# The weighted sum of V in the 64-wide attention layer: two fp16 parts of each operand, or both operands in fp32

### What does this kernel compute?

```python
def _L1_cond_ref(x, t, ...):
    b, n, d = x.shape                    # b = 4, n = 512, d = 256, H = 16, HD = 64
    h = _ln(x, ln1_g, ln1_b) + shift
    qkv = (h @ Wqkv.T).reshape(b, n, 3, H, HD)
    q = _ln(qkv[:, :, 0].transpose(0, 2, 1, 3), qn_g, qn_b)
    k = _ln(qkv[:, :, 1].transpose(0, 2, 1, 3), kn_g, kn_b)
    v = qkv[:, :, 2].transpose(0, 2, 1, 3)
    scores = jnp.einsum('bhnd,bhmd->bhnm', q, k) / jnp.sqrt(jnp.float32(HD))
    attn = jax.nn.softmax(scores, axis=-1)
    o = jnp.einsum('bhnm,bhmd->bhnd', attn, v)
    o = o.transpose(0, 2, 1, 3).reshape(b, n, H * HD)
    x = x + o @ Wout.T
    ...
```

### What does the change do?

In the wide layer's `weigh`, the stationary operand is the fp32 tile of `m_PT` itself and the moving one V in fp32 (`m_VF`, with the column of ones): one fp32 matmul where four fp16 ones stood. The remainders of the probabilities, the fp16 parts of V, one of ScalarE's two copies of V and their semaphores are gone. `m_VF` and `m_OT` get memory of their own. `WPB` is 3, as `PB` is; the other layers are untouched.

```diff
-                m.VP = sb("m_VP", [P, 2, TT, WH, WVW], F16, within=s1)
+                m.VF = sb("m_VF", [P, TT, WH, WVW], within=s1)
...
-                m.PT = sb("m_PT", [P, PB, TT * T], within=s1)
-                m.PL = sb("m_PL", [P, PB, TT * T], F16, within=s1)
+                m.PT = sb("m_PT", [P, WPB, TT * T], within=s1)
+                m.OT = sb("m_OT", [P, WC, T], within=s1)
...
-                m.VF = m.PT[:, 0, :].rearrange("p (t h d) -> p t h d", h=WH, d=WD)
-
-                m.OT = m.PL[:, 0:2, :].rearrange("p a n -> p (a n)").bitcast(F32).rearrange("p (c t) -> p c t", t=T)
...
-            pool.tensor_tensor(m.VP[:, 1, t, :, 0:WD], m.VF[:, t, :, :], m.VP[:, 0, t, :, 0:WD], ALU.subtract)\
-                .then_inc(L.s_vp, 1)
...
-                pool.wait_ge(L.s_ops, 1 + i * HEADS + j * WH + min(WH, h + AHEAD + 1))
-                wide_low_parts(pool, g, L, i, j, h, LOW_POOL, L.s_lo_pool)
...
-def wide_low_parts(eng, g, L, i, j, h, slots, s_ready):
-    n = g.m
-    for s in slots:
-        if h >= PB:
-            eng.wait_ge(L.s_pv_done, i * HEADS + j * WH + h - PB + 1)
-        eng.wait_ge(L.s_b_free, i * HEADS * TT + (j * WH + h) * TT + s + 1)
-        b0, wd = L.b_base[s], L.b_width[s]
-        eng.tensor_tensor(n.PL[:, h % PB, b0:b0 + wd], n.PT[:, h % PB, b0:b0 + wd],
-                          high(n.PT, h)[:, b0:b0 + wd], ALU.subtract).then_inc(s_ready, 1)
...
-            act.copy(m.VP[:, 0, t, :, 0:WD], v).then_inc(L.s_vf, 1)
-            act.copy(m.VF[:, t, :, :], v).then_inc(L.s_vf, 1)
+            act.copy(m.VF[:, t, :, 0:WD], v).then_inc(L.s_vf, 1)
...
-                wide_low_parts(dve, g, L, i, j, h, LOW_DVE, L.s_lo_dve)
...
                     pe.wait_ge(L.s_o_free, k + 1)
-                    pe.wait_ge(L.s_lo_dve, len(LOW_DVE) * (k + 1))
-                    pe.wait_ge(L.s_lo_pool, 1 + len(LOW_POOL) * (k + 1))
+                    pe.wait_ge(L.s_b_free, (k + 1) * TT)
                 for t in tiles_now:
                     for s in range(TT):
                         a = s * T + t * P
-                        for part, weights in enumerate((high(m.PT, h), m.PL[:, h % PB, :])):
-                            for v in (0, 1):
-                                mm = pe.matmul(PS[:, 6, t * WVW:(t + 1) * WVW], weights[:, a:a + P],
-                                               m.VP[:, v, s, h, :], start=s + part + v == 0,
-                                               stop=(s, part, v) == (TT - 1, 1, 1))
+                        mm = pe.matmul(PS[:, 6, t * WVW:(t + 1) * WVW], m.PT[:, h % WPB, a:a + P],
+                                       m.VF[:, s, h, :], start=s == 0, stop=s == TT - 1)
```

More of the change, by code:

```diff
@@ L177, in wide_semaphores @@
     L.s_vf = sem("w_vf")
-    L.s_vp = sem("w_vp")
     L.s_tq_full = sem("w_tq_full")
@@ L190, in wide_semaphores @@
     L.s_b_free = sem("w_b_free")
-    L.s_lo_dve = sem("w_lo_dve")
-    L.s_lo_pool = sem("w_lo_pool")
     L.s_pv_done = sem("w_pv_done")
@@ L1150 @@
 BITS = 30
-LOW_DVE, LOW_POOL = (0,), (1, 2, 3)
+WPB = 3
 OT_BANKS = (0, 1, 2, 6)
@@ L1221, in wide_pool @@
         pool.wait_ge(L.s_ones, 3 + odd)
[L1222 to L1230, removed]
-            pool.tensor_tensor(m.VP[:, 1, t, :, 0:WD], m.VF[:, t, :, :], m.VP[:, 0, t, :, 0:WD], ALU.subtract)\
-                .then_inc(L.s_vp, 1)
+    pool.memset(m.VF[:, :, :, WD], 1.0).then_inc(L.s_ones, 1)
+    pool.wait_ge(L.s_ones, 5)
     def remainder(i, j, h):
         k, own = i * HEADS + j * WH + h, OWN[h % 2]
-        pool.wait_ge(L.s_lo_pool, 1 + len(LOW_POOL) * (i * HEADS + j * WH + max(0, h - AHEAD)))
         pool.wait_ge(L.s_ops, 1 + k)
@@ L1242, in prepare @@
     def prepare(i, j):
-        values(i, j)
         for h in (0, 1):
@@ L1298, in squares @@
             if t == 0:
-                act.wait_ge(L.s_ones, 6)
+                act.wait_ge(L.s_ones, 5)
                 act.wait_ge(L.s_pv_done, k * WH // TT)
-                act.wait_ge(L.s_vp, k)
-            act.copy(m.VP[:, 0, t, :, 0:WD], v).then_inc(L.s_vf, 1)
-            act.copy(m.VF[:, t, :, :], v).then_inc(L.s_vf, 1)
+            act.copy(m.VF[:, t, :, 0:WD], v).then_inc(L.s_vf, 1)
     def operand(i, j, p):
@@ L1337, in body @@
                 for s in range(TT):
-                    if h >= PB:
-                        act.wait_ge(L.s_pv_done, i * HEADS + j * WH + h - PB + 1)
+                    if h >= WPB:
+                        act.wait_ge(L.s_pv_done, i * HEADS + j * WH + h - WPB + 1)
                     act.wait_ge(L.s_b_full, i * HEADS * TT + (j * WH + h) * TT + s + 1)
-                    act.activation(m.PT[:, h % PB, s * T:(s + 1) * T], PS[:, 2 + s % 2, :], ACT.Exp,
+                    act.activation(m.PT[:, h % WPB, s * T:(s + 1) * T], PS[:, 2 + s % 2, :], ACT.Exp,
                                    scale=L.scale).then_inc(L.s_b_free, 1)
@@ L1385, in wide_vector @@
     dve.sem_inc(L.s_o_free, 1)
-    for s in (L.s_resid, L.s_lo_pool, L.s_ops, L.s_hi2):
+    for s in (L.s_resid, L.s_ops, L.s_hi2):
         dve.sem_inc(s, 1)
@@ L1438, in prepare @@
             first_parts(i, j, h)
-    dve.wait_ge(L.s_ones, 6)
+    dve.wait_ge(L.s_ones, 5)
     prepare(0, 0)
@@ L1530, in project @@
                 pe.wait_ge(L.s_qkn, 2 * (k - 1))
-                pe.wait_ge(L.s_vf, 2 * (k - 1))
+                pe.wait_ge(L.s_vf, k - 1)
             for a in range(3):
@@ L1543, in turn_heads @@
             pe.wait_ge(L.s_qkn, 2 * (i * 2 * TT + j * TT + TT))
-            pe.wait_ge(L.s_vf, 2 * (i * 2 * TT + j * TT + TT))
+            pe.wait_ge(L.s_vf, i * 2 * TT + j * TT + TT)
         for a in (0, 1):
@@ L1622, in weigh @@
                         a = s * T + t * P
-                        for part, weights in enumerate((high(m.PT, h), m.PL[:, h % PB, :])):
-                            for v in (0, 1):
-                                mm = pe.matmul(PS[:, 6, t * WVW:(t + 1) * WVW], weights[:, a:a + P],
-                                               m.VP[:, v, s, h, :], start=s + part + v == 0,
-                                               stop=(s, part, v) == (TT - 1, 1, 1))
+                        mm = pe.matmul(PS[:, 6, t * WVW:(t + 1) * WVW], m.PT[:, h % WPB, a:a + P],
+                                       m.VF[:, s, h, :], start=s == 0, stop=s == TT - 1)
                 if TT - 1 in tiles_now:
                     mm.then_inc(L.s_pv_done, 1)
-            pe.wait_ge(L.s_vp, i * 2 * TT + j * TT + TT)
+            pe.wait_ge(L.s_vf, i * 2 * TT + j * TT + TT)
             pe.wait_ge(L.s_resid, 1 + i * 4 + j * 2)
-            pe.wait_ge(L.s_ones, 6)
+            pe.wait_ge(L.s_ones, 5)
             first_scores(0, range(TT))
@@ L1670, in body @@
             pe.wait_ge(L.s_qkn, 2 * (ni * 2 * TT + nj * TT + TT - 1))
-            pe.wait_ge(L.s_vf, 2 * (ni * 2 * TT + nj * TT + TT - 1))
+            pe.wait_ge(L.s_vf, ni * 2 * TT + nj * TT + TT - 1)
             turn_outputs(i, j)
```

### What does the profiler show before the change?

How to read it: one execution, slowest core, us unless ns; L and a number is a source line. 1 busy time by engine, 2 the same in 40 slices (tenths; PEclk the granted TensorE clock), 3 DMA queues, 4 the chain that set the end, 5 groups by cost and what they waited for, 6 DMA issues and landing times.

```text
span 3003.7 us, 46653 instructions
## 1 busy us (share of the span) xinstructions
PE 2169.7 (72%) x16433; PEld 1366.3 (45%) x16433; DVE 1897.4 (63%) x4245; ACT 915.5 (30%) x1281; POOL 1002.6 (33%) x786
## 2 busy tenths in 40 slices
PE   3677776877587687687687379277877787777876
PEld 2243443434254354354345367154545555454554
DVE  3775758594867867867865442275764747575662
ACT  0332324241333333333334022032322323232331
POOL 2342435152334334334334032233322323342431
PEclk7576676867798898898899589657668587887887
DMA  6104040601000000000000233514135060404220
GB/s 151 29 26 40 1 64 1 109 1 65 22 1 1 9 1 1 9 1 1 8 1 10 78 122 103 94 42 63 30 33 71 3 109 2 64 14 51 36 29 28
DMA packets 74060, 114.60 MB, mean 38 GB/s; under 512 B 5356, under 2 KB 67180, under 8 KB 69752
## 3 DMA queue, kind: packets, MB, share of 16 engines
q1 hardware_dynamic: 70776, 107.56, 19.0%
q0 software_dynamic: 3072, 4.20, 0.7%
HBM read 86.54 MB, written 25.19 MB: 37 GB/s over the span
## 4 chain that ended last, share of the span: by engine, by line
PE 31%; issue 25%; DVE 22%; DMA 8%; POOL 7%; ACT 4%; SPq 3%; DVEq 0%; POOLq 0%; ACTq 0%
DMA KS<-parts 7%; PE PS L1535 4%; POOL PL L949 4%; PE PS L1625 3%; DVE NEG L857 3%; SPq L593 3%; DVE m_NEG L1454 2%; PE PS L1015 2%; PE PS L1947 2%; PE PS L1958 2%; DVE m_QS L1432 2%; POOL QKP L656 2%; PE PS L980 2%; PE PS L1589 2%; PE PS L1043 2%
## 5 line engine op out<-in xcount | busy, mean ns | idle before, releaser
L949 POOL TENSOR_TENSOR PL<-PT 128x512 f16<-128x512 f32 (+2 forms) x320 | 416.7, 1308 | 865.8 <-ACT PT L741 848.8
L857 DVE TENSOR_REDUCE NEG<-PS 128x1 f32<-128x512 f32 (+4 forms) x640 | 369.0, 605 | 206.1 <-PE PS L1015 143.4
L1015 PE MATMUL PS<-KS,QS 96*128 96x512 bf16 (+3 forms) x768 | 315.2, 455 | 238.1 <-DMA KS<-parts 109.6
L741 ACT ACTIVATE PT<-PS 128x1024 f32<-128x1024 f32 (+1 forms) x320 | 285.3, 895 | 405.6 <-PE PS L1043 271.3
L1043 PE MATMUL PS<-QS,KS 98*128 98x512 bf16 (+3 forms) x768 | 272.8, 457 | 57.1 <-ACT QS L732 56.3
L1275 POOL TENSOR_TENSOR m_PL<-m_PT 128x512 f16<-128x512 f32 x192 | 207.5, 1091 | 140.5 <-ACT m_PT L1341 136.1
L1015 PEld LDWEIGHTS PS<-KS,QS 96*128 96x128 bf16 x768 | 81.4, 115 | 347.1 <-DVE NEG L857 169.6
L1589 PE MATMUL PS<-m_KS,m_QS 128*128 128x512 f16 x256 | 122.4, 491 | 160.2 <-DVE m_NEG L1454 129.3
L732 ACT COPY QS<-PS 2x1024 bf16<-2x1024 bf16 x96 | 96.4, 1004 | 414.3 <-PE PS L1029 412.9
L911 DVE TENSOR_TENSOR TMP<-PS,G 128x512 f32<-128x512 f32 x48 | 33.2, 692 | 298.3 <-PE PS L1132 239.9
L1341 ACT ACTIVATE m_PT<-PS 128x512 f32<-128x512 f32 x256 | 150.3, 597 | 224.2 <-PE PS L1610 222.5
(11 more groups left out here) (228 smaller groups left out, 4345.7 us busy)
## 6 DMA issues: line engine op xcount, KB each, us to landing
parts<-QKP SPq DMA_DIRECT2D x36, 512.0 KB, 2.9
QS<-parts SPq DMA_DIRECT2D x72, 256.0 KB, 12.6
KS<-parts SPq DMA_DIRECT2D x72, 256.0 KB, 17.2
e_W<-in_w_fc1e SPq DMA_DIRECT2D x8, 1024.0 KB, 4.8
e_W<-in_w_fc2e SPq DMA_DIRECT2D x8, 1024.0 KB, 6.9
w_fc<-in_fc SPq DMA_DIRECT2D x6, 1024.0 KB, 13.4
w_ada<-in_ada SPq DMA_DIRECT2D x3, 1536.0 KB, 7.8
G<-gates SPq DMA_DIRECT2D x3, 1024.0 KB, 4.7
```

The costliest lines, as they stand in the source:

```text
L741: act.activation(n.PT[:, h % PB, b0:b0 + wd], PS[:, bank:bank + 2, :].rearrange("p a b -> p (a b)")[:, 0:wd], ACT.Exp, scale=L.scale).then ...
L857: dve.tensor_reduce(n.NEG[:, j, t0:t0 + nt], PS[:, k % 2, 0:nt * keys].rearrange("p (a b) -> p a b", b=keys), AX.X, ALU.max, negate=True). ...
L949: eng.tensor_tensor(n.PL[:, h % PB, c0:c1], n.PT[:, h % PB, c0:c1], high(n.PT, h)[:, c0:c1], ALU.subtract)\
L1015: mm = pe.matmul(PS[:, k % 2, col:col + nk], n.QS[0:KROWS, h, t * P:(t + 1) * P], n.KS[0:KROWS, h, k0:k0 + nk], start=True, stop=not L.causal)
```

### How long did it take before?

| | |
|---|---|
| median of three runs | 2998.51 us (2998.01 to 2999.78) |
| the profiled execution's span | 3003.7 us |
| busy in the span: TensorE / its weight loads | 2169.7 us (72%) / 1366.3 us (45%) |
| busy: VectorE / ScalarE / GpSimd | 1897.4 us (63%) / 915.5 us (30%) / 1002.6 us (33%) |
| wide layer's attention, from 810 to 1640 us: TensorE / VectorE / ScalarE / GpSimd busy | 618.2 / 602.2 / 303.9 / 305.6 of 830 us |
| granted TensorE clock there | 0.90 of full speed |

### What was expected?

In the wide layer's attention TensorE and VectorE, both near full, take turns. Longer sums +70, collision -20, VectorE's remainders -23 and copies -5 made +22 us; a lean higher gave 3028 us, range 2980 to 3085 us.

### Did it help?

The edit cost 2.6% of the run time.

The changed kernel took 3076.77 us (median of 4 runs, 3075.62 to 3080.72) against 2999.15 us of the kernel before on the same chip: a ratio of 1.0256, 95% interval 1.0242 to 1.0271. It is 77.6 us slower. That lies inside the range given; the forecast, 3028 us, stood 29 us above the time before.

What follows compares the result with a forecast made beforehand.

Steps and rivals of the forecast that it cites:

- the price of an fp32 instruction: Wide layer's weighted sum: estimated 0.107 us per fp32 instruction at full clock, from 8-column matmuls at clock 0.50.
- the direction: Whole kernel: the change makes it slower, given a chance of 0.71.
- the rival that stayed away: Weighted sum: fp32 load does not overlap with the 65 moving columns, about 3120 us; no separate chance given.
- the way to 2975 us: First five heads of each half: VectorE alone paces, hiding longer sums; about 45 us show; no separate chance given.
- how much of the longer sums shows: Wide layer's attention: three quarters of TensorE's added 95 us shows, +70 us.
- the saved work: Wide layer's attention: removed remainders and copies, with the collision gone, give back 48 us.
- a collision with GpSimd: VectorE's copy at L1433 is slowed by GpSimd's remainders; removing them returns about 20 us.
- VectorE's remainders: Wide layer's attention: half of VectorE's removed 46.8 us counts, 23 us, since TensorE's turns take their place.
- ScalarE's copies: Wide layer's attention: of 19.6 us of removed copies, 5 us count, one per half where one ends a wait.
- The step that failed: the clock: TensorE, with less idle time, may be granted a higher clock; put at nothing.
- The lean from 22 to 29 us: Whole kernel: forecast set above the +22 us sum, at 3028 us, since TensorE's extra time delays other work.
- delays of the shared bank: Wide layer's attention: TensorE's extra time delays reading of the shared bank; reason for leaning higher, no separate size given.

### Why the change made the kernel slower, and where the prediction fell short

**The measured outcome in three numbers.** The main cause is that an fp32 instruction of the weighted sum took 0.105 us against 0.030 us of an fp16 one, while their number was only halved. (The wide layer works through its heads in eight groups of eight, called halves here.) The fp32 product costs about 84 us more than the four fp16 ones where the clock stays up at the ends of the halves; with the change's 65 moving columns the clock falls there, for another 36 us; the work that is saved gives back 41 us. That is +79 us, and +78 us was measured. Each number is one pair of runs. With the remainders gone and four fp16 instructions per block kept, the kernel took 2957 us against 2998 us. With the fp32 product and 120 moving columns in place of 65, it took 3041 us (3041 - 2957 = 84). With the change's 65 columns it took 3077 us (3077 - 3041 = 36).

The numbers have some 10 us of noise: against the kernel before, the 2957 us are a ratio of 0.9810 to 0.9878 and the 3041 us one of 1.0097 to 1.0162. The split between the longer sums and the clock is rougher than their total. The granted clock over the attention was 0.88 with the fp16 product and 0.91 with 120 columns, so the 84 us holds a gain of clock; by my estimate from these clocks and the lengths of 835 and 915 us it is at most some 20 us. The clock was 0.89 over 874 us in the kernel before and 0.87 over 949 us after the change; by the same estimate the clock then weighs some 30 us at most from the kernel before, and the longer sums accordingly more.

**Right: the price of an fp32 instruction.** The prediction took it from the 8-column fp32 matmuls of another part of the kernel, halved for their clock: 0.107 us. (Its line, 3.80 us for 17, gives 0.224 us at the low clock and not 0.215; all 64 of them took 13.84 us, which is 0.216.) In the changed kernel eight instructions, one tile of a head's sum, took 0.84 us, or 0.105 us each, and 0.81 and 0.89 us with 33 and 120 columns. Nearly four times the columns add a tenth to the time, so the columns move in the shadow of something longer. That this is the load of the fp32 tile is the reading that fits; no run varied the load alone. The fp16 instructions took 0.030 us each, so half as many instructions take 1.75 times as long. The Trainium skill states under "TensorE: Matmul & The Clock Gate", in the section on weight-path perf modes, that the fast weight load is on for 128 weights whose type is not fp32. The trace agrees as far as it goes: 0.105 us with fp32 weights and 0.030 us with fp16 ones, at the same 65 columns.

**Right: the direction, and the rival that stayed away.** The fear that an fp32 load doesn't overlap with the moving columns, which stood at 3120 us, did not come true: 55 more columns added 6 ns to an instruction. Nor did VectorE hide the longer sums in the first heads of a half, which was the way to 2975 us. VectorE's waits for the sums grew from 121.5 us in 51 waits to 273.2 us in 64, one for every head.

**A little low: how much of the longer sums shows.** The prediction counted 70 us of 95, three quarters. With 120 columns, 84 us showed. By my estimate from the chain, 64 heads grow by 64 x (3.58 - 1.98) = 102 us there, so it is four fifths. All heads' sums share one PSUM bank, so VectorE and TensorE take turns at it; that this is why so much shows is likely, but no run separates it.

**Right: the saved work.** Counted at 48 us (20 for a collision with GpSimd, 23 for VectorE's remainders, 5 for ScalarE's copies), measured at 41 us with the short fp16 sums, in a pair of kernels whose interval, 37 to 57 us, holds both. The remainders alone were worth 41 us with the fp32 sums of 65 columns and 38 us with 120, so nothing clear of noise is left for the copies. It has the parts that were named: VectorE's 46.8 us of remainders are gone, and a copy of VectorE's, which the prediction took to wait for GpSimd, came down from 587 ns to 280 ns on average, 20 us for 64 of them. What each part was worth was not measured. That together they worked as nearly a fixed amount, with short and with long sums, was not expected.

**The step that failed: the clock.** The prediction said that "a TensorE with less idle time may be granted a higher clock, which I put at nothing". The clock went the other way, and the term was worth 36 us, nearly half of the 78 us. Behind a stretch of fp32 sums at the end of each eight heads the granted clock fell from 1.00 to 0.50, with TensorE busy for the whole of the 8 us around the fall. One head's sum took 5.26 us there, against 3.83 us in the same place with 120 columns, and the unchanged projection behind it 7.05 us instead of 5.23 us. More idle time is not what separates the kernels: TensorE was busy 3.19 of 4 us just ahead of the fall, and as much in the same place of the kernel before and of the one with 120 columns, which both kept their clock. What the runs varied is the number of columns that move under the same fp32 loads: 120 kept the clock at 1.00 there, 65 let it fall, and 33 left it lower for longer and took 3154 us. The kernel before moves 65 columns per load too, but in 0.030 us instead of 0.105 us. The Trainium skill's page "TensorE: Matmul & The Clock Gate" explains falling clocks, under "HAM oscillation", by waits that leave TensorE idle. In the 12 us ahead of this fall the longest wait is 0.8 us, and the kernels that kept their clock have it as well, so the measurement decides. How the chip arrives at the clock is not shown by these runs.

A hint stood in the profile before. The 8-column fp32 matmuls from which the price was taken ran at a granted clock of 0.50. They did not lower it: it had fallen while TensorE was idle for 7.92 us ahead of them. But it stayed at 0.50 through 13.84 us of uninterrupted work, while in the changed kernel it came back to 0.95 and then 1.00 as the fp32 projection with 512 columns ran (7.05 us). Here a stretch ahead of them and one among them (busy us of TensorE and its loads first, the clock third from the end):

```profile
1656.00:1660.00 4.00, 0.00 (x0) 0.00 (x0) 0.36 (x6) 0.00 (x0) 0.00 (x0) 0.50 0.99 389
```

```profile
1664.00:1668.00 4.00, 4.00 (x21) 4.00 (x20) 0.00 (x0) 0.00 (x0) 0.00 (x0) 0.50 0.80 338
```

The prediction read the clock as a number to divide by, and did not ask what such matmuls do to it.

From the prediction's sum of 22 us to the measurement: 36 us for the clock, 84 - 70 = 14 us more for the longer sums (in part because 120 columns cost a little more than 65), and 48 - 41 = 7 us less saved, which makes 79 us. That this meets the 78 us so closely is in part luck, given the noise of the terms. The lean from 22 to 29 us went the right way, but for delays of the shared bank and not for the clock.

### What carries over to other kernels?

Count a matmul by the larger of its load and its moving columns, at the types that it has: fewer instructions with an fp32 stationary tile can cost more than several fp16 ones, if few columns move. When a price is taken from rows at a low clock, ask what the clock does before and during such work, and look at what follows it, since unchanged neighbours pay too. To test for that, move more columns under the same loads: if the kernel gets faster and the granted clock stays up, as here, the clock was part of the cost. Here that bought back 36 of the 78 us, and the fp16 product was still faster.

### What did the runs show of the hardware that was not expected?

- The granted clock can fall to 0.50 while TensorE is busy all the time: 4.00 of 4.00 us at a clock of 0.70, and again 4.00 of 4.00 us at 0.50, in and behind a run of fp32 matmuls with 65 moving columns.
- Adding 55 unused columns to each of 1024 matmuls made the kernel 36 us faster (3076.8 to 3041.2 us), and 39 us faster with the remainders still made (3118.1 to 3079.5 us).
- An fp32 instruction with a 128 x 128 stationary tile took 0.101, 0.105 and 0.111 us at full clock with 33, 65 and 120 moving columns.
